# GpSimd makes W_proj's 32 extra columns; two direct score tiles instead of three; q's first half stacked by itself; first logits in VectorE's idle time

## What was changed

- The extra columns of W_proj (W_proj times the blocks of c_fc_2, less its mean) were made by TensorE in turn `m` at step 11, from a transposed W_proj and a centred `f2_blocks`. Now GpSimd makes them in seven instructions, one for each of steps 6 to 12: a product of 1,152 elements, sums of 576, 288, 96 and 96, then a subtraction of the mean, for which VectorE sums W_proj once, ahead of the fill. The two inputs that only `m` used (576 and 48 KB) are gone.
- Two direct tiles instead of three; the third tile waits for stacked operands. q's first half is stacked as soon as it is ready, under a semaphore of its own (`first_in`), the second later; head 3 is stacked after step 13 instead of in the opening.
- The first half of the first logits, their exponentials, sums and weighing run between the opening matmuls, the second half as before in the fill.
- The turns for v, the group weights and the next group's q move: group weights to steps 3 and 5, q's halves to steps 5 to 7 and 8 to 13 (from 8 to 11 and 12 to 15). The stacking of the first group weights is queued at 1.1 instead of 1.5 steps behind their split, which puts it ahead of the log-sum rows of head 0 in the queue's order.

```diff
@@ -68,7 +68,7 @@
 
 WARM = (12, 4, 6)
 
-DIRECT = 3
+DIRECT = 2
 
 QK0 = (("q", 0), ("k", 0), ("k", 1), ("q", 1))
 
@@ -95,8 +95,8 @@
 
 
 SIDE = [
-    ("v", 0, 0, over(0, 3)), ("g", 0, 0, (4,)), ("g", 0, 1, (5,)), ("v", 0, 1, over(6, 2)),
-    ("lse", 0, 0, (8,)), ("q", 1, 0, over(8, 4)), ("m", 0, 0, (11,)), ("q", 1, 1, over(12, 4)), ("logit", 1, 0, (16,)), ("lse", 1, 0, (17,)),
+    ("v", 0, 0, over(0, 3)), ("g", 0, 0, (3,)), ("v", 0, 1, over(3, 2)), ("g", 0, 1, (5,)),
+    ("q", 1, 0, over(5, 3)), ("lse", 0, 0, (8,)), ("q", 1, 1, over(8, 6)), ("logit", 1, 0, (15,)), ("lse", 1, 0, (17,)),
     ("logit", 1, 1, (18,)), ("k", 1, 0, over(19, 3)), ("k", 1, 1, over(22, 3)), ("lse", 2, 0, (25,)),
     ("v", 1, 0, over(26, 4)), ("g", 1, 0, (30,)), ("g", 1, 1, (32,)), ("lse", 3, 0, (33,)),
     ("v", 1, 1, over(34, 4)), ("q", 2, 0, over(38, 3)), ("lse", 4, 0, (41,)),
@@ -110,7 +110,7 @@
     ("proj", 2, 0, (99, 100)), ("proj", 2, 1, (101, 102)),
 ]
 
-CENTRE_AT = 7
+W_PART_AT, W_PART_STEPS = 6, 7
 
 X_PART_AT, X_PART_STEPS = 18, 7
 
@@ -186,7 +186,7 @@
             if (g > 0 or what == "g") and split_step(what, g, piece) == step]
 
 
-def metaformer_layer(nc, x, w_qkv, w_proj, w_proj_last, gp_blocks, t_param, fc1, fc2, fc2_blocks, w_proj_t, p1, p2_blocks, out):
+def metaformer_layer(nc, x, w_qkv, w_proj, w_proj_last, gp_blocks, t_param, fc1, fc2, p1, p2_blocks, out):
     x_t = x.rearrange("(t p) c -> t p c", p=P)
     out_t = out.rearrange("(t p) c -> t p c", p=P)
 
@@ -206,7 +206,8 @@
         f2_s = sb("f2_s", [P, KIN])
         p1_s = sb("p1_s", [P, FB, KRON])
         p2_s = sb("p2_s", [P, DIM])
-        f2_blocks, f2_sum, f2_mean = sb("f2_blocks", [P, KC, KRON]), sb("f2_sum", [P, 1]), sb("f2_mean", [P, 1])
+        f2_sum, f2_mean = sb("f2_sum", [P, 1]), sb("f2_mean", [P, 1])
+        w_sum, w_mean = sb("w_sum", [P, KC]), sb("w_mean", [P, KC])
         ident = sb("ident", [P, P])
         tpar = sb("tpar", [P, 8])
         minus_half, minus_one = sb("minus_half", [P, 1]), sb("minus_one", [P, 1])
@@ -254,7 +255,12 @@
         xn = attn_flat[:, 0:TT * DIM].rearrange("p (t c) -> p t c", c=DIM)
         fc1_raw = attn_flat[:, TT * DIM:TT * DIM + FF]
         hidden_s = attn_flat[:, 0:HIDDEN * CH].rearrange("p (f n) -> p f n", n=CH)
-        w_proj_t_raw = attn_flat[:, TT * DIM + FF:TT * DIM + FF + KC * DIM].rearrange("p (k d) -> p k d", d=DIM)
+        w_work = attn_flat[:, 3 * TOK:RING * TOK]
+        w_blocks = w_work[:, 0:KC * DIM].rearrange("p (k j i) -> p k j i", k=KC, i=KIN)
+        w_rows = w_work[:, 0:KC * DIM].rearrange("p (a i) -> p a i", i=KIN)
+        w_halves = w_work[:, KC * DIM:KC * DIM + 6 * KC * KRON].rearrange("p (a i) -> p a i", i=6)
+        w_thirds = w_work[:, KC * DIM + 6 * KC * KRON:KC * DIM + 9 * KC * KRON].rearrange("p (a i) -> p a i", i=3)
+        w_pair = w_work[:, KC * DIM + 9 * KC * KRON:KC * DIM + 10 * KC * KRON]
 
         z4 = g_hi[:, :].rearrange("p (t r j) -> p t r j", r=P // KRON, j=KRON)
 
@@ -278,6 +284,7 @@
         last_attn = [sem(f"last_attn{c}") for c in range(AV_PARTS)]
         last_in, centred_ok, x_part_ok, x_part_step = (
             sem("last_in"), sem("centred_ok"), sem("x_part_ok"), sem("x_part_step"))
+        first_in, w_part_step, wide_ok = sem("first_in"), sem("w_part_step"), sem("wide_ok")
         ident_ok, const_ok, ones_ok = sem("ident_ok"), sem("const_ok"), sem("ones_ok")
         t_neg, t_exp, t_act, t_dve, fc1_ok = sem("t_neg"), sem("t_exp"), sem("t_act"), sem("t_dve"), sem("fc1_ok")
 
@@ -321,6 +328,11 @@
 
             return side_free if side_bank(turn) == SIDE_BANK else alt_free
 
+        def stacked_by(hd):
+
+            g, h = divmod(hd, HG)
+            return 6 * 16 * (g + 1) - (3 * 16 if h == 0 else 0)
+
         def turns_at(s):
 
             return [item[:3] for item in SIDE if item[3][-1] + 1 == s]
@@ -340,8 +352,7 @@
             sp.dma_start(wqkv[:, 0, 2, :, :], w_qkv[:, 0, 2, :, :]).then_inc(v_in, 16)
             sp.dma_start(fc1_raw, fc1).then_inc(fc1_in, 16)
             sp.dma_start(wqkv[:, 1:GROUPS, :, :, :], w_qkv[:, 1:GROUPS, :, :, :]).then_inc(qkv_in, 16)
-            for dst, src in ((f2_s[:, :], fc2), (f2_blocks[:, :, :], fc2_blocks), (w_proj_t_raw, w_proj_t),
-                             (wproj[:, :, 0:DIM], w_proj), (w_last[:, 0:DIM], w_proj_last), (p1_s[:, :, :], p1),
+            for dst, src in ((f2_s[:, :], fc2), (wproj[:, :, 0:DIM], w_proj), (w_last[:, 0:DIM], w_proj_last), (p1_s[:, :, :], p1),
                              (p2_s[:, :], p2_blocks)):
                 sp.dma_start(dst, src).then_inc(weights_in, 16)
 
@@ -398,22 +409,33 @@
 
             def load_last(_):
 
-                wait_taken(sp, "m", 0, 0)
+                sp.wait_ge(wide_ok, 1)
                 for c in range(AV_PARTS):
                     sp.dma_start(w_last[HEAD_DIM * c:HEAD_DIM * (c + 1), DIM:WIDE],
                                  wproj[P - HEAD_DIM:P, KC - 1, DIM:WIDE]).then_inc(last_in, 16)
 
-            sp.wait_ge(qk0_hi, qk0_count("k", 1))
-            stack_k(0, (0, 2))
-            sp.wait_ge(qk0_lo, qk0_count("k", 1))
-            stack_k(0, (1,))
-            sp.wait_ge(qk0_hi, qk0_count("q", 1))
-            stack_q(0, (0, 1))
-            sp.wait_ge(qk0_lo, qk0_count("q", 1))
-            stack_q(0, (2,))
-            for hd in range(1, HG):
+            def stack_first_q(half, signal):
+
+                cols = slice(half * CH, (half + 1) * CH)
+                sp.wait_ge(qk0_hi, qk0_count("q", half))
+                for r, part in enumerate((q_hi, q_hi, q_lo)):
+                    if part is q_lo:
+                        sp.wait_ge(qk0_lo, qk0_count("q", half))
+                    sp.dma_start(q_st[HEAD_DIM * r:HEAD_DIM * (r + 1), 0, cols].bitcast(F32),
+                                 part[rows_of(0), cols].bitcast(F32)).then_inc(signal, 16)
+
+            def stack_both(hd):
                 stack_q(hd)
                 stack_k(hd)
+
+            stack_first_q(0, first_in)
+            sp.wait_ge(qk0_hi, qk0_count("k", 1))
+            stack((k_hi, k_lo, k_hi), k_st, rows_of(0), 0, first_in, (0, 2))
+            sp.wait_ge(qk0_lo, qk0_count("k", 1))
+            stack((k_hi, k_lo, k_hi), k_st, rows_of(0), 0, first_in, (1,))
+            stack_first_q(1, stacked[0])
+            for hd in (1, 2):
+                stack_both(hd)
 
 
             jobs = []
@@ -423,11 +445,12 @@
                     passed = TT * (hd - HG) + TT + LAG
                     jobs.append((max(split_step("q", g, PIECES - 1) + 1, passed), restack_q, hd))
                     jobs.append((max(split_step("k", g, PIECES - 1) + 1, passed + 0.1), restack_k, hd))
-                jobs.append((max(split_step("g", g, PIECES - 1) + 1.5,
+                jobs.append((max(split_step("g", g, PIECES - 1) + (1.5 if g > 0 else 1.1),
                                   TT * (hd - G_SLOTS) + TT + LAG + 0.5), stack_g, hd))
                 jobs.append((SIDE[side_turn("lse", hd, 0)][3][0] + 1.2, load_lse, hd))
                 jobs.append((TT * hd + TT + LAG + AV_LAG + 0.7, load_attn, hd))
-            jobs.append((side_done("m", 0, 0) + 1.3, load_last, 0))
+            jobs.append((W_PART_AT + W_PART_STEPS + 1.3, load_last, 0))
+            jobs.append((LAG + 0.2, stack_both, HG - 1))
             for _, job, hd in sorted(jobs, key=lambda j: j[0]):
                 job(hd)
 
@@ -497,13 +520,45 @@
                             pool.wait_ge(g_stacked[slot], 6 * 16 * (HG // G_SLOTS) * g)
                     else:
                         for h in range(HG):
-                            pool.wait_ge(stacked[h], 6 * 16 * g)
+                            pool.wait_ge(stacked[h], stacked_by(HG * (g - 1) + h))
                 if what == "q":
                     split(q_src, q_hi, q_lo, piece, q_split)
                 elif what == "k":
                     split(kg_src, k_hi, k_lo, piece, k_split)
                 else:
                     split(kg_src, g_hi, g_lo, piece, g_split)
+
+            def w_part(n):
+
+                if n == 0:
+                    pool.wait_ge(centred_ok, 3)
+                    pool.tensor_tensor(w_blocks, wproj[:, :, 0:DIM].rearrange("p k (j i) -> p k j i", i=KIN),
+                                       f2_s[:, :].unsqueeze(1).unsqueeze(1).broadcast_to([P, KC, KRON, KIN]),
+                                       ALU.mult).then_inc(w_part_step, 1)
+                    return
+                pool.wait_ge(w_part_step, n)
+                m = wproj[:, :, DIM:WIDE]
+                if n == 1:
+                    pool.tensor_tensor(w_halves, w_rows[:, :, 0:6], w_rows[:, :, 6:12], ALU.add).then_inc(w_part_step, 1)
+                elif n == 2:
+                    pool.tensor_tensor(w_thirds, w_halves[:, :, 0:3], w_halves[:, :, 3:6], ALU.add).then_inc(w_part_step, 1)
+                elif n == 3:
+                    pool.tensor_tensor(w_pair, w_thirds[:, :, 0], w_thirds[:, :, 1], ALU.add).then_inc(w_part_step, 1)
+                elif n == 4:
```

(147 more changed lines are left out.)

## What the kernel has to compute

```python
def conv(x, W_qkv, gp_w, t_param, W_proj):          # 12 heads of 32, 1,024 tokens, 384 channels
    q, k, v = split_heads(x @ W_qkv)
    attn = softmax(q @ k.T * 32 ** -0.5, axis=-1)
    gw = softmax(q @ gp_w.T / softplus(t_param), axis=-1)   # 20 group logits per head and token
    attn = attn * (gw @ gw.T)
    attn = attn / (attn.sum(axis=2) + 1e-8)          # sum over the queries
    return (attn @ v) @ W_proj
def ffn(x):
    h = gelu(x @ kron(c_fc_1, c_fc_2).T)             # c_fc_1 (1536, 32), c_fc_2 (1, 12)
    return h @ kron(c_proj_1, c_proj_2).T            # c_proj_1 (32, 1536), c_proj_2 (12, 1)
x = x + conv(layernorm(x, eps=1e-6))
x = x + ffn(layernorm(x, eps=1e-5))
```

## Baseline

| | |
|---|---|
| time, median of 3 runs | 341.59 us (341.53 to 342.53) |
| the profiled execution's own time | 340.97 us |
| span of the slowest core (of all cores) | 339.2 us (337.4 to 339.2) |
| TensorE busy | 327.7 us, 97% |
| VectorE, ScalarE, GpSimd busy | 271.1, 253.3, 164.0 us |
| TensorE busy from 100 to 200 us of the span | 99.38 us |
| TensorE's granted clock from 30 to 35 us, cores 0 to 7 | 0.67, 0.66, 0.50, 0.66, 1.00, 0.50, 1.00, 0.50 |
| DMA share from 20 to 40 us | 0.93 to 1.03 |
| chain that ended last | PE 85%, DVE 6%, ACT 4%, issue 3%, DMA 2% |

### Its profile

How to read it: one execution, slowest core, us unless ns; L and a number is a source line. 1 busy time by engine, 2 the same in 40 slices (tenths; PEclk the granted TensorE clock), 3 DMA queues, 4 the chain that set the end, 5 groups by cost and what they waited for, 6 DMA issues and landing times.

```text
span 339.2 us, 6269 instructions; the slowest of 8 cores (337.4 to 339.2 us)
## 1 busy us (share of the span) xinstructions
PE 327.7 (97%) x2062; PEld 209.5 (62%) x2062; DVE 271.1 (80%) x510; ACT 253.3 (75%) x396; POOL 164.0 (48%) x376
## 2 busy tenths in 40 slices
PE   6999989999999999999999999999999999999895
PEld 6878776566665666666655656656466564544662
DVE  3526977999889988979899999999988987665732
ACT  2334898888889888888887898889998886641682
POOL 4490334465663945347864639435443445552300
PEclk9996999999999999999999999999999999997999
DMA  7899726032037260430423604417040030000022
GB/s 187 203 287 252 169 55 135 2 86 58 15 78 164 55 141 17 112 88 6 95 62 85 150 17 97 104 32 161 18 93 16 12 85 19 8 10 12 1 84 104
DMA packets 14290, 28.62 MB, mean 84 GB/s; under 512 B 4370, under 2 KB 9138, under 8 KB 14130
## 3 DMA queue, kind: packets, MB, share of 16 engines
q1 hardware_dynamic: 13250, 26.92, 32.7%
q10 hardware_dynamic: 1008, 1.30, 1.4%
HBM read 6.08 MB, written 1.57 MB: 23 GB/s over the span
## 4 chain that ended last, share of the span: by engine, by line
PE 85%; DVE 6%; ACT 4%; issue 3%; DMA 2%; POOL 0%; SPq 0%; DVEq 0%; POOLq 0%
PE ps L936 17%; PE ps L983 14%; PE ps L955 13%; PE ps L917 11%; PE ps L856 6%; PE ps L864 4%; PE ps L773 3%; DVE attn L1202 3%; PE ps L889 3%; ACT neg_s L696 2%; PE ps L1042 2%; DVE neg_s L1183 2%; PE ps L1054 2%; PE ps L1068 2%; DMA y<-x 2%
## 5 line engine op out<-in xcount | busy, mean ns | idle before, releaser
L696 ACT ACTIVATE neg_s<-neg_s,neg_max 128x1024 f32<-128x1024 f32 x96 | 110.6, 1152 | 35.1 <-DVE neg_s L1183 34.5
L1183 DVE TENSOR_SCALAR_CACHE_REDUCE neg_s<-ps 128x1024 f32<-128x1024 f32 x96 | 116.5, 1219 | 17.3 <-PE ps L917 16.0
L1202 DVE CUSTOM_DVE_ANT_0 attn<-ps,attn 128x1024 f32<-128x1024 f32 x96 | 117.0, 1218 | 12.0 <-ACT attn L685 8.2
L685 ACT ACTIVATE attn<-ps 128x1024 f32<-128x1024 f32 x96 | 97.2, 1013 | 8.7 <-PE ps L936 8.1
L551 POOL TENSOR_TENSOR crec<-csum,minus_one 128x1 f32<-128x1 f32 x96 | 52.8, 550 | 80.1 <-DVE csum L1202 80.0
L955 PE MATMUL ps<-gb_st,ga_st 96*128 96x512 f32 x192 | 71.4, 453 | 1.6 <-DVE csum L1202 1.3
L936 PE MATMUL ps<-q_st,k_st 98*128 98x512 f32 x192 | 70.3, 447 | 0.2
L983 PE MATMUL ps<-attn,vc 128*32 128x256 f32 x768 | 61.1, 391 | 0.2 <-POOL vc L560 0.2
L917 PE MATMUL ps<-k_st,q_st 96*128 96x512 f32 x186 | 59.9, 404 | 0.1
L936 PEld LDWEIGHTS ps<-q_st,k_st 98*128 98x128 f32 x192 | 28.6, 188 | 39.3 <-issue 26.4
L917 PEld LDWEIGHTS ps<-k_st,q_st 96*128 96x128 f32 x186 | 34.7, 191 | 8.5 <-DVE neg_s L1183 0.6
(11 more groups left out here) (116 smaller groups left out, 340.4 us busy)
## 6 DMA issues: line engine op xcount, KB each, us to landing
k_st<-k_hi SPq DMA_DIRECT2D x24, 128.0 KB, 2.4
q_st<-q_hi SPq DMA_DIRECT2D x24, 128.0 KB, 2.4
ga_st<-g_hi SPq DMA_DIRECT2D x24, 128.0 KB, 2.3
gb_st<-g_hi SPq DMA_DIRECT2D x24, 128.0 KB, 2.4
k_st<-k_lo SPq DMA_DIRECT2D x12, 128.0 KB, 2.4
q_st<-q_lo SPq DMA_DIRECT2D x12, 128.0 KB, 2.4
ga_st<-g_lo SPq DMA_DIRECT2D x12, 128.0 KB, 2.3
gb_st<-g_lo SPq DMA_DIRECT2D x12, 128.0 KB, 2.4
```

Source lines behind the costliest of these rows:

```text
L685: act.activation(attn[:, j % RING, :], wide(st_bank(j)), ACT.Exp).then_inc(st_exp, 1)
L696: act.activation(neg_s[:, s % COPIES, :], neg_s[:, s % COPIES, :], ACT.Exp, bias=neg_max[:, s:s + 1], scale=-1.0, accum_out=row_sum[:, s:s ...
L1183: dve.tensor_scalar(neg_s[:, s % COPIES, :], wide(s_bank(s)), -1.0, 3.4e38, ALU.mult, ALU.min, accum_out=neg_max[:, s:s + 1]).then_inc(s_m ...
L1202: dve.tensor_tensor_reduce(a, wide(gg_bank(j)), a, 1.0, 1e-8, ALU.mult, ALU.add, csum[:, j:j + 1]).then_inc(a_ok, 1)
```

## On the chip

New time over old: 1.0179, so slower.

The changed kernel takes 348.40 us (median of 5 runs) where the kernel before, on the same chip, takes 341.62 us: ratio 1.0179, 95% interval 1.0156 to 1.0202. By that ratio it is about 6.1 us slower, outside the range that was forecast. Ratios here leave out executions in which part of the chip ran at a lower clock, as in the one of these five that took 361.82 us; medians hold them all.

What follows compares the result with a forecast made beforehand. The prediction took TensorE to bound the kernel once the fill is over: 1.5 us less work behind the full steps' start, minus a 0.4 us later start, gives 1.1 us less, so 340.5 us, range 338.0 to 342.8 us.

Steps and rivals of the forecast that it cites:

- TensorE bounds the kernel behind the start of the full steps: After the fill: the end moves with the full steps' start, forecast 0.4 us later, and the TensorE work left behind it.
- the splits of the group weights start 4 us earlier: GpSimd before the full steps: the opening's shift lets the four splits start near 36.6 us and end near 46.2 us.
- GpSimd's terms: Extra columns on GpSimd: product about 2.7 us, next two sums 1.4 and 0.8 us, sharing the engine with 4.6 us of splits.
- The queue's new order: Before the full steps: 3.8 us of stacks ahead of 1.3 us of log-sum rows, all issued by 51.3 us.
- three pieces fewer of the next heads' q: TensorE behind the full steps' start: about three fewer pieces of about 0.5 us each remain, saving 1.5 us.
- The clock: TensorE idling before the full steps may lose clock there; slower cores had 0.50 from 30 to 35 us; no size given.
- The other side: GpSimd's columns delay splits 2.5 us more, log-sum rows stall TensorE until 56 us: about 343 us; chance of slower 0.20.
- the turn of 1.93 us: Turn `m`, which held TensorE until 51.24 us, ahead of the first group-weight product, counted as TensorE work removed.

Runs made afterwards that it cites:

- the last kernel: The changed kernel with all three parts moved, plus 12 unused matmuls in TensorE's wait for the first group-weight product: 342.57 us, ratio 1.0005 against the kernel before.

## Looking back

### Why the prediction was wrong

The main cause: the change starts the full steps (those with transposed scores and group weights) 5.8 us later on the median core (the first group-weight product at 58.6 instead of 52.8 us; on the slowest cores 59.67 instead of 53.14 us), and TensorE, idle for 5 us ahead of them, comes back at half clock (0.50 from 56 to 62 us on the slowest core). Three things delay the start: VectorE waits for all weights and sums W_proj ahead of the first logits (moved into the fill: 3.6 us earlier), the log-sum rows stand behind the group-weight stacks in the queue (put ahead again: 2.5 us), and GpSimd's columns stand among the splits (put behind them: 1.2 us). With all three moved, the kernel was 0.74% slower than the one before instead of 1.79%; with TensorE kept busy in the remaining wait too, it was level, at 1.0005 (0.9980 to 1.0031).

- **That TensorE bounds the kernel behind the start of the full steps, and the start decides: right.** From the first group-weight product to the end the slowest core took 286.1 us before and 286.3 us after; on cores that kept their clock near the end it took about 0.8 us more than before, which is part of what the lost clock cost.
- **That the opening would let the splits of the group weights start 4 us earlier, near 36.6 us: the step that failed first.** On the slowest core they started at 41.59 us, 0.85 us later than on the slowest core before. The forecast passed over VectorE's new wait for all weight transfers, which stands ahead of the first logits: it idled 4.57 us and then summed W_proj for 1.34 us, while the logits had been ready since 25.4 us and needed no weight. With wait and sums moved into the fill, the splits started at 36.1 to 37.2 us on seven of eight cores, where the forecast had them, the first product 3.6 us earlier on the median core, and the ratio fell from 1.0179 to 1.0121. The Trainium skill, under "PSUM — Partial Sum Buffer", section "Engine vs sequencer instructions", says that the queues of ScalarE, VectorE and GpSimd are strictly first in, first out; the trace agrees, with logits ready at 25.4 us and taken at 29.16 us, behind the sums.
- **GpSimd's terms: right in size.** The product and the two sums took 2.66, 1.37 and 0.68 us (2.7, 1.4 and 0.8 forecast). But they cost less than they take: with all seven instructions put behind the splits, the splits took 1 us less (8.3 to 8.4 instead of 9.4 us), since ScalarE held them up anyway: GpSimd then waited 1.73 us for a copy and 1.76 us for the log sum. This 1 us could not be seen in the time (ratio 1.0201, 1.0175 to 1.0227).
- **The queue's new order: counted, and too lightly.** The forecast added 3.8 us of stacks and 1.3 us of rows, near the measured 3.6 and 1.4 us, but set the splits' end to 46.2 us (measured: 50.99 us), so that the order seemed to cost 0.4 us. That 0.4 us doesn't follow from its own terms either: the last issue at 51.3 us and 1.8 us to the product give 53.1 us, where the product stood before. TensorE needs the log-sum rows a step ahead of the stacks, and waited 5.06 us for them. With the rows first again, the product started 2.5 us earlier and the ratio was 1.0153 (1.0130 to 1.0176).
- **That three pieces fewer of the next heads' q behind the start, 1.5 us, would come back: right in the count, wrong in the gain.** One piece lies there instead of four. But with all three parts moved and the clock kept, the stretch from the product to the end took 285.2 us against 285.3 us before. TensorE was busy for 16.88 of the first 18 us instead of 17.59 us and waited in their place, 0.41 and 0.33 us for VectorE's products and 0.30 us for ScalarE's exponential. VectorE was busy for 16.8 of the 18 us in both.
- **The clock: named, but not priced.** The granted clock is 1.00 from 40 to 52 us on the slowest core and 0.55 from 55 to 60 us, behind the 5.06 us wait; between 52 and 70 us six of eight cores had 0.81, 3.4 us of clock lost, and none lost any before the change. Unused matmuls in the wait kept the clock and took 1.8 us off the stretch behind it, both in the changed kernel and in the one with all three parts moved, on cores that lost no clock again near the end. With 12 of them, which fit the wait, the ratio fell from 1.0074 to 1.0005. The Trainium skill, under "TensorE: Matmul & The Clock Gate", section "What's actually happening", has it that "the default state is throttled, and activity releases the throttle"; the trace agrees for the slowest core: the first pair of transposed scores behind the wait took 1.19 us, a later one at 66.14 us 0.73 us.
- **The other side was named as GpSimd holding the splits and a stall until 56 us, for 343 us.** The stall went to 57.33 us, and the cause was mostly VectorE's wait and the queue's order. The measured 348.4 us lies 5.6 us above the range.

Where the expected gain went: the turn of 1.93 us that TensorE was freed of stood ahead of the first group-weight product, which waited for its last stack even then: 0.42 to 0.68 us are shown on three cores, and on the slowest the stack was issued at 50.73 us, took about 2.4 us to land (the median of such transfers), and the product started at 53.14 us. So removing the turn alone could only lengthen that wait. The head start of the fill was gone before the log sum: with sums, columns and rows moved, the third maximum after the first stood at 34.1 us against 35.6 us (medians), but GpSimd's log-sum subtraction at 44.0 us against 44.2 us. ScalarE has a copy of q newly ahead of the log sum, 0.60 us; that it and ScalarE's waits took the rest is argued, not tested. Two direct tiles instead of three, and q stacked in halves, were not tried by themselves; with everything else moved they leave no loss that these runs could see.

The three moves gave 3.6, 1.2 and 2.5 us of start, 7.3 us one by one and 5.8 us together, so they overlap. The times moved by less, since the slowest of eight cores counts, and cores that lose clock in the fill start later than the others: 56.18 against 51.71 us at the extremes of the last kernel.

### What to carry to other kernels

Before crediting an earlier stage, look at each new wait in program order and ask what stands behind it on that engine: here a wait for weights that nothing else needed for another 15 us (GpSimd's product ran at 42.75 us) held the logits. Queue transfers by the moment at which their reader needs them, not by when their writer is done. Work taken off the bounding engine just ahead of a wait buys nothing, and where it leaves the engine idle it can cost clock behind the wait.

### What the runs showed of the hardware

- TensorE's clock fell around short waits. With all three parts moved, core 1 idled 0.72, 0.40 and 2.05 us in the 5 us ahead of the first product, and its granted clock was 1.00 until 51 us and 0.50 (1.2 instead of 2.4 GHz) from 52 to 58 us: pairs of transposed scores took 1.06 us, then 0.69 us. The stretch from the product to the end took 1.8 us longer than on a core that kept its clock. In the kernel before, a wait of 0.68 us there (core 6) left the clock at 1.00.
- The clock also fell with TensorE shown busy throughout: before the change it was 0.50 from 30 to 35 us on three cores with 5.00 of 5 us busy, and 1.00 on two others in the same stretch. In the profiled execution of the last kernel the cores that kept 1.00 there started the first product at 51.7 to 53.3 us, the three that lost it at 54.9 to 56.2 us.
- A 128-column f32 matmul of 128 rows appears as two instructions and took 0.22 us from start to start: 38 of them took 8.40 us, from 51.65 to 60.05 us.
